# An adapter and FFN kernel with a rewritten opening: first tile in halves, flags spread by a matmul, loops unrolled

### What does this kernel compute?

```python
# layer 0, per batch: adapter
hidden = gelu(x @ down_W.T + down_b)                       # 512 -> 128
valid  = (id >= 0) & (id < 16);  idx = clip(id, 0, 15)
out    = where(valid, hidden @ expert_W[idx].T + expert_b[idx], hidden)
hidden = (out + domain_emb[idx]) @ up_W.T + up_b           # 128 -> 512
x1     = layernorm(hidden + x) * ln_gamma + ln_beta
# layer 1, per batch: FFN of the expert chosen for the batch
h = gelu(x1 @ Wi[e] + bi[e])                               # 512 -> 2048
y = layernorm(h @ Wo[e] + bo[e] + x1) * gamma[e] + beta[e] # 2048 -> 512
```

### Which lines change?

- The first tile's `xT` comes in four quarters, two k by 256 tokens each (`pair(j)`, `half(j)`), in place of four k parts of 512 tokens. ACT issues two, loads its table, then issues the other two. `first_round`, `first_down`, `first_hidden` and `first_hid_rest` handle a quarter or half; DVE takes the residuals of quarters 0 and 1, POOL those of 2 and 3, after two `add_up_bias`.
- `ids_all` is not transferred. DVE computes four flags in one row, PE multiplies a row of ones by them (1 matmul, 4 columns), DVE copies the result to `valid`.
- The expert matrix is `valid * expert` alone, split by one ACT and one DVE instruction. The identity part becomes `exp_off`, and two matmuls (`exp_off` by either part of `up_w`) are added to each `fold_product`. POOL's five instructions become one.
- The rest of the down weights moves from POOL to DVE; the expert bias of batch 0 from DVE to ACT. `down_b` travels with the expert.
- The normalisation of s = 0 and 1 is interleaved, one group at a time. PE's order puts quarters 2 and 3 behind the up products of s = 0 and 1, and transposes group 0 before the up product of group 2. Only `keep_warm` of 8 and 3 remain, both ahead of the first product.
- POOL does all four `wi_rest` before the second pair of `inverse_root`, and `add_out_bias` of tile 0 moves into chunks 1 to 4.
- `xt_round(1, 0)`, `xt_round(1, 1)` and their rests go ahead of the early gelus; tile 0's gelus read `bi` directly.
- `vec0` is issued ahead of chunk 0's weights. The loop over tiles is written out.

```diff
-WARM = (14, 1, 12, 6)
+WARM = (8, 3)
...
-        exp_off = down_raw[:, 0:A]
+        exp_raw = sb("exp_raw", [P, BATCH, A + 3])
+        down_b = exp_raw[:, 0, A + 2:A + 3]
+        exp_off = [fold_w[:, b, 1, 0:A] for b in range(BATCH)]
...
+        def fold_bank(b):
+            return ps0[:, 1, :] if b else ps_h[:, 0, :]
+        def half(j):
+            return slice(j // 2 * HALF, (j // 2 + 1) * HALF)
+        def pair(j):
+            return slice(j % 2 * 2, j % 2 * 2 + 2)
...
-        def for_tiles(eng, tile):
-            tile(0, 0, 0, 0)
-            with eng.Fori(0, (TILES - 2) // 2) as i:
-                tile(2 * i + 1, 1, i // 2, (i + 1) // 2)
-                tile(2 * i + 2, 0, (i + 1) // 2, (i + 1) // 2)
-            tile(TILES - 1, (TILES - 1) % 2, BATCH - 1, None)
+        def for_tiles(tile):
+            for t in range(TILES):
+                tile(t, t % 2, t // PER_BATCH, (t + 1) // PER_BATCH if t + 1 < TILES else None)
...
-            sp.dma_start(ids_all[:, :], ids_d[:, 0:BATCH].to_broadcast([P, BATCH])).then_inc(ids_all_landed, 16)
             sp.dma_start(up_raw, upW_d).then_inc(up_landed, 16)
...
+            sp.dma_start(vec0[:, :, :], vec0_d[:, 1:3, :].to_broadcast([P, 2, D])).then_inc(vec0_landed, 16)
             load_w(0, 0)
-            sp.dma_start(vec0[:, :, :], vec0_d[:, 1:3, :].to_broadcast([P, 2, D])).then_inc(vec0_landed, 16)
             load_w(0, 1)
...
             pool.wait_ge(valid_ready, 1)
...
+            pool.tensor_scalar(exp_off[0], ident[:, :], valid[:, 1, 0:1], None, ALU.mult).then_inc(exp_off_ready, 1)
+            def first_rest(j):
+                pool.wait_ge(xt_hi, j + 1)
+                part = x1t[1][:, :, pair(j), half(j)]
+                pool.tensor_tensor(part[:, 1], xt_raw[:, pair(j), half(j)], part[:, 0].bitcast(F32),
+                                   ALU.subtract).then_inc(xt_split, 1)
             pool.wait_ge(up_b_landed, 16)
-            for s in range(SUB):
-                add_up_bias(0, 1, s, 0)
+            add_up_bias(0, 1, 0, 0)
+            add_up_bias(0, 1, 1, 0)
+            first_rest(2)
+            first_rest(3)
             inverse_root(0, 0, 0)
+            add_up_bias(0, 1, 2, 0)
             inverse_root(0, 0, 1)
+            add_up_bias(0, 1, 3, 0)
             wi_rest(0, 0)
             wi_rest(0, 1)
+            wi_rest(0, 2)
+            wi_rest(0, 3)
             inverse_root(0, 0, 2)
             inverse_root(0, 0, 3)
-            wi_rest(0, 2)
-            wi_rest(0, 3)
             wo_rest(0, 0)
...
-            for s in range(SUB):
-                add_out_bias(0, 0, s, 0)
...
-                    if c in (1, 2, 3, 4) and not (isinstance(t, int) and t == 0):
-                        inverse_root(1, t - 1, c - 1)
+                    if c in (1, 2, 3, 4):
+                        if isinstance(t, int) and t == 0:
+                            add_out_bias(0, 0, c - 1, 0)
+                        else:
+                            inverse_root(1, t - 1, c - 1)
...
-            for k in range(KD):
-                act.dma_start(xt_raw[:, k, :], xT_d[0, :, k, :]).then_inc(xt_first[k], 16)
+            for j in (0, 1):
+                act.dma_start(xt_raw[:, pair(j), half(j)], xT_d[0, :, pair(j), half(j)]).then_inc(xt_first[j], 16)
             act.wait_ge(const_ready, 2)
             act.activation(warm[:, :], neghalf[:, :], ACT.Gelu)
+            for j in (2, 3):
+                act.dma_start(xt_raw[:, pair(j), half(j)], xT_d[0, :, pair(j), half(j)]).then_inc(xt_first[j], 16)
+            def first_round(j):
+                act.wait_ge(xt_first[j], 16)
+                act.activation(x1t[1][:, 0, pair(j), half(j)], xt_raw[:, pair(j), half(j)], ACT.Copy).then_inc(xt_hi, 1)
             def xt_round(u, k):
...
-            for k in range(KD):
-                xt_round(0, k)
+            def expert_round():
+                act.wait_ge(valid_ready, 1)
+                act.wait_ge(exp_landed[0], 16)
+                act.activation(exp_w[:, 0, :], exp_raw[:, 0, 0:A], ACT.Identity,
+                               scale=valid[:, 0, 0:1]).then_inc(exp_hi, 1)
+            def first_expert_bias():
+                act.activation(hid_b[:, :], exp_raw[:, 0, A:A + 1], ACT.Identity, scale=valid[:, 0, 0:1],
+                               bias=exp_raw[:, 0, A + 1:A + 2]).then_inc(act_step, 1)
+                act.wait_ge(act_step, 1)
+                act.activation(exp_b[:, 0, :], hid_b[:, :].to_broadcast([P, P]), ACT.Copy).then_inc(act_step, 1)
+                act.wait_ge(act_step, 2)
+                act.activation(exp_b[:, 1, :], exp_b[:, 0, :].bitcast(F32), ACT.Identity, scale=-1.0,
+                               bias=hid_b[:, :]).then_inc(exp_b_ready, 1)
+            first_round(0)
+            first_round(1)
...
-            act.wait_ge(down_landed, 16)
...
+            expert_round()
+            first_expert_bias()
+            first_hidden(0, half_hi)
             fold_round(0)
+            first_round(2)
+            first_round(3)
             wi_round(0, 0, 0)
+            first_hidden(2, hid_hi)
             wi_round(0, 0, 1)
             x1t_round(0, 0, 0)
+            wi_round(0, 0, 2)
             x1t_round(0, 1, 0)
-            for c in range(2, WI_AHEAD):
-                wi_round(0, 0, c)
+            wi_round(0, 0, 3)
...
+            xt_round(1, 0)
+            xt_round(1, 1)
...
-                    if more and c in (0, 1):
+                    if more and c in (0, 1) and not (isinstance(t, int) and t == 0 and c == 0):
...
+            is_valid, is_not = flags[:, 0:BATCH], flags[:, BATCH:2 * BATCH]
+            step(dve.tensor_scalar(is_valid, ids[:, 0, :], 0.0, None, ALU.is_ge))
+            step(dve.tensor_scalar(is_not, ids[:, 0, :], float(E0), None, ALU.is_lt))
+            step(dve.tensor_tensor(is_valid, is_valid, is_not, ALU.mult))
+            dve.tensor_scalar(is_not, is_valid, -1.0, 1.0, ALU.mult, ALU.add).then_inc(flags_ready, 1)
...
+            def first_rest(j):
+                dve.wait_ge(xt_hi, j + 1)
+                part = x1t[1][:, :, pair(j), half(j)]
+                dve.tensor_tensor(part[:, 1], xt_raw[:, pair(j), half(j)], part[:, 0].bitcast(F32),
+                                  ALU.subtract).then_inc(first_split, 1)
+            def first_hid_rest(j, ready, done):
+                dve.wait_ge(ready, 1)
+                dve.tensor_tensor(hid[:, 1, half(j)], ps0[:, j // 2, half(j)], hid[:, 0, half(j)].bitcast(F32),
+                                  ALU.subtract).then_inc(done, 1)
...
+            def expert_rest(b):
+                dve.scalar_tensor_tensor(out=exp_w[:, 1, :], in0=exp_raw[:, b, 0:A], scalar=valid[:, 0, b:b + 1],
+                                         in1=exp_w[:, 0, :].bitcast(F32), op0=ALU.mult,
+                                         op1=ALU.subtract).then_inc(exp_w_ready, 1)
             def expert_matrix(b):
...
+                dve.tensor_scalar(exp_off[b], ident[:, :], valid[:, 1, b:b + 1], None,
+                                  ALU.mult).then_inc(exp_off_ready, 1)
...
+                step(dve.tensor_scalar(exp_w[:, 0, :], exp_raw[:, b, 0:A], valid[:, 0, b:b + 1], None, ALU.mult))
+                expert_rest(b)
...
-            dve.wait_ge(ids_all_landed, 16)
...
             dve.wait_ge(down_landed, 16)
-            dve.tensor_copy(down_w[:, 0, :, :], chunks(down_raw[:, 0:D])).then_inc(down_w_hi, 1)
-            for k in range(KD):
-                xt_rest(0, k)
+            step(dve.tensor_copy(down_w[:, 0, :, :], chunks(down_raw[:, :])))
+            dve.tensor_tensor(down_w[:, 1, :, :], chunks(down_raw[:, :]), down_w[:, 0, :, :].bitcast(F32),
+                              ALU.subtract).then_inc(down_w_ready, 1)
+            dve.wait_ge(flags_spread, 1)
+            dve.tensor_copy(valid[:, 0:2, :], ps0[:, 1, 0:2 * BATCH].rearrange("p (i b) -> p i b", b=BATCH)).then_inc(valid_ready, 1)
+            first_rest(0)
+            first_rest(1)
             dve.wait_ge(up_w_hi, 1)
...
+            dve.wait_ge(exp_hi, 1)
             dve.wait_ge(valid_ready, 1)
-            expert_bias(0)
-            hid_rest(0)
+            expert_rest(0)
+            dve.wait_ge(first_split, 2)
+            dve.sem_inc(xt_split, 2)
+            first_hid_rest(0, half_hi, half_split)
             fold_rest(0)
...
             adapter_sum(0, 0, 0, acc_part(0))
+            first_stats(0)
+            first_var(0)
+            dve.wait_ge(vec0_landed, 16)
+            first_center(0)
             adapter_sum(0, 1, 0, acc_part(1))
-            dve.wait_ge(vec0_landed, 16)
-            adapter_rows(0, (0, 1), 0, acc_part)
+            first_scale(0)
+            first_stats(1)
+            first_var(1)
+            first_center(1)
+            first_hid_rest(2, hid_hi, hid_split)
+            first_scale(1)
...
+            xt_rest(1, 0)
+            xt_rest(1, 1)
...
-                    if more and c in (0, 1):
```

(70 more changed lines are left out.)

91 lines of the change are left out of this document (42 added, 49 removed).

### Where does the old version spend its time?

How to read it: one execution, slowest core, us unless ns; L and a number is a source line. 1 busy time by engine, 2 the same in 40 slices (tenths; PEclk the granted TensorE clock), 3 DMA queues, 4 the chain that set the end, 5 groups by cost and what they waited for, 6 DMA issues and landing times.

```text
span 772.6 us, 10642 instructions
## 1 busy us (share of the span) xinstructions
PE 760.2 (98%) x3418; PEld 631.2 (82%) x3418; DVE 518.7 (67%) x1064; ACT 347.8 (45%) x601; POOL 468.5 (61%) x401
## 2 busy tenths in 40 slices
PE   8999999999999999999999999999999999999996
PEld 6878888888888888888888888888888888888885
DVE  6676883788647894588837898268873788545115
ACT  3354444534445445444445344444444544443432
POOL 5766654676637756386654955548654675646434
PEclk9999999999999999999999999999999999999998
DMA  9930000220003100128211200022000110001001
GB/s 320 407 139 1 1 0 1 96 68 1 1 8 117 42 1 1 70 89 307 79 58 69 96 0 1 3 93 71 1 1 1 56 54 1 0 14 42 1 0 54
DMA packets 17049, 45.70 MB, mean 59 GB/s; under 512 B 2274, under 2 KB 2530, under 8 KB 16098
## 3 DMA queue, kind: packets, MB, share of 16 engines
q1 hardware_dynamic: 16274, 43.67, 15.8%
q10 hardware_dynamic: 720, 1.31, 0.6%
HBM read 36.59 MB, written 8.39 MB: 58 GB/s over the span
## 4 chain that ended last, share of the span: by engine, by line
PE 96%; DVE 2%; DMA 1%; ACT 0%; issue 0%; POOL 0%; ACTq 0%; POOLq 0%
PE acc L751 15%; PE acc L753 15%; PE acc L752 15%; PE ps_h L751 15%; PE ps_h L753 15%; PE ps_h L752 15%; PE ps L751 2%; PE ps L752 2%; PE ps L753 2%; DMA xt_raw<-in_xT 1%; PE ps_h L823 0%; DVE x1t L590 0%; DVE xt L525 0%; DVE rows L638 0%; ACTq L389 0%
## 5 line engine op out<-in xcount | busy, mean ns | idle before, releaser
L274 POOL TENSOR_TENSOR wi<-w_raw,wi 128x512 fp32r<-128x512 f32 x128 | 168.2, 1315 | 247.6 <-ACT wi L418 247.2
L433 ACT ACTIVATE h<-ps_h,bi_now 128x512 fp32r<-128x512 f32 x126 | 86.9, 690 | 339.3 <-PE ps_h L753 339.2
L595 DVE TENSOR_TENSOR h<-ps_h,h 128x512 fp32r<-128x512 f32 x126 | 86.8, 689 | 169.8 <-ACT ps_h L434 168.8
L752 PE MATMUL acc<-wo,h 128*128 128x512 f32 x512 | 199.2, 389 | 0.0
L753 PE MATMUL acc<-wo,h 128*128 128x512 f32 x512 | 199.2, 389 | 0.0
L751 PE MATMUL acc<-wo,h 128*128 128x512 f32 x512 | 199.2, 389 | 0.0
L751 PE MATMUL ps_h<-x1t,wi 128*128 128x512 f32 (+1 forms) x512 | 197.7, 386 | 0.4 <-DVE x1t L590 0.2
L752 PE MATMUL ps_h<-x1t,wi 128*128 128x512 f32 (+1 forms) x512 | 197.5, 386 | 0.0
L753 PE MATMUL ps_h<-x1t,wi 128*128 128x512 f32 (+1 forms) x512 | 197.5, 386 | 0.0
L280 POOL TENSOR_TENSOR wo<-w_raw,wo 128x512 fp32r<-128x512 f32 x128 | 166.2, 1299 | 7.0 <-ACT wo L424 7.0
L584 DVE STREAM_TRANSPOSE ps<-rows 32x128 f32<-32x128 f32 x448 | 144.2, 322 | 5.6
(11 more groups left out here) (129 smaller groups left out, 587.3 us busy)
## 6 DMA issues: line engine op xcount, KB each, us to landing
w_raw<-in_w SPq DMA_DIRECT2D x32, 512.0 KB, 8.4
rows<-in_x SPq DMA_DIRECT2D x32, 256.0 KB, 2.7
out<-rows SPq DMA_DIRECT2D x32, 256.0 KB, 2.0
xt_raw<-in_xT SPq DMA_DIRECT2D x7, 1024.0 KB, 4.9
vec<-in_vec SPq DMA_DIRECT2D x2, 768.0 KB, 10.8
xt_raw<-in_xT ACTq DMA_DIRECT2D x4, 256.0 KB, 6.4
vec<-in_vec SPq DMA_DIRECT2D x1, 512.0 KB, 6.8
down_raw<-in_down ACTq DMA_DIRECT2D x1, 256.5 KB, 2.8
```

Source lines behind the costliest of these rows:

```text
L274: pool.tensor_tensor(slot[:, 1], w_raw[:, c, 0, :].rearrange("p (k i) -> p k i", k=KD), slot[:, 0].bitcast(F32), ALU.subtract).then_inc(wi ...
L433: act.activation(h[:, c % H_RING, 0, :], bank, ACT.Gelu, bias=bias)
L595: dve.tensor_tensor(h[:, c % H_RING, 1, :], hidden_bank(t, c), h[:, c % H_RING, 0, :].bitcast(F32), ALU.subtract).then_inc(h_split, 1)
L752: pe.matmul(out, left[0], right[1], start=False, stop=False)
```

### What were the times without the change?

| | before |
|---|---|
| median of 3 runs | 774.4 us (774.24 to 774.51) |
| the profiled execution | 774.38 us |
| its span, first to last instruction | 772.6 us |
| PE busy | 760.2 us, 3418 matmuls |
| DVE / ACT / POOL busy | 518.7 / 347.8 / 468.5 us |
| HBM read / written | 36.59 / 8.39 MB |

### Did it help?

The kernel now needs 0.63% less time.

The changed kernel takes 769.59 us (median of 6 runs, 769.10 to 769.93), the kernel before 774.38 in the same comparison. The ratio is 0.9937, 95% interval 0.9925 to 0.9950: **faster by 4.8 us, 0.63%**. I had forecast 771.0, faster by 3.4; the range, 769.4 to 773.4, holds the result at its low end. Beside later kernels it was measured again, at 769.61. The profiled execution of the first measurement took 769.93, with a span of 768.1, as against 774.38 and 772.6: 4.45 earlier.

A forecast was written before the change was run, and what follows sets the result against it. PE is full from 45.06 to 765.90, so the opening's chain over all engines and a PE wait in tile 0 bound the gain: 2.7 + 1.1 - 0.45 = 3.35 us off 774.4, forecast 771.0, range 769.4 to 773.4.

The forecast's parts named there:

- The bound: Whole kernel: PE is busy from 45.06 to 765.90, so only the opening and PE's 0.73 us before 45.06 can give time.
- The loop: Loop over tiles written out: no order changes and PE never idles at loop ends, so cost and gain 0.
- The head: Start of the opening, load to fold: first up product at 13.3 instead of 15.21, second load kept at 7.95.
- The two groups: Opening, sums and normalisation of groups 0 and 1: both split at 23.0, against first early product at 24.58 before.
- The rest of the opening: From 23.0, early chunks and groups 2 and 3: 30.2 without handovers, 30.6 with eight at 0.05; gain 2.7 us.
- second halves: Second halves of the early products, where PE's unbroken run begins: forecast at 30.6, against 33.29 before.
- The corrections: Tile 0: PE's wait for tile 1's xT (42.57 to 45.06) shrinks by 1.1; fold_product(1)'s added matmuls lose 0.45.
- The two more products: Two matmuls added to fold_product(1) inside PE's unbroken run: 0.45 us lost.
- The clock: Opening: PE gaps of 0.9 to 1.5 us drop it to 1.2 GHz, +8.5, time 779.5; chance 0.12 shared with starved engine.
- The larger gain: Opening behind 23.0 bound by PE alone, no handover loss: 29.7, time 770.0; chance included in the forecast's 0.66.
- rival 1: Opening: the two groups not split earlier, a tight place costs 1.5 us; 32.2, time 772.7, chance 0.22.
- the last case: Clock falls in the opening or unrolled code starves an engine: chance 0.12, half of it close to the old time.

The follow-up runs named there:

- the run with the shortened list: Changed kernel with batch 1's fold at three products again and DVE's four expert-bias steps moved behind the rest of h of chunk 4; 769.23 us.
- the kernel that was to have the one shorter: Changed kernel with the issue of quarters 2 and 3 held until the first gelu is done, to queue behind the expert's load; 770.79 us.

### Why was the prediction right, step by step?

**The bound** was read rightly: the opening and the hole in tile 0, and nothing in the full run. PE's busy time fell by 3.7 us, mostly small matmuls, and 4.8 us of time went.

**The loop**: 0, shown by its own run to within 0.9 us.

**The head**: forecast first up product 13.3, measured 12.75 and 12.04 in two profiles. The step that was off is the second load: I kept 7.95, it had landed by 7.17, and by 6.2 in the other profile. I had put the load of quarters 2 and 3 behind ACT's table load; in fact ACT's queue issued them from 2.21 on while the table was loading (2.15 to 3.43). So the expert's load was not issued ahead of them, as I had it, but at 3.53, behind them. And where I called it no bound, it was the one in that trace: the fold's last releaser was the expert's rest, and the chain of waits passes through that load for 5.45 us. The flags by matmul moved the head by 0.6 or more (fold at 9.91 against 10.49), for which I had allowed at most 0.5. But by the runs above most of an earlier head is lost again at the quarters.

**The two groups**: from the first up product to the first early one, forecast 9.7, measured 9.77 (10.29 in the second trace, where the head was earlier and the quarters were the later chain; so the close agreement is in part luck). The steps agree: sum 0.70, statistics 0.70, centring 0.75, scaling 0.74, and POOL's root in time. "PE comes to the fourth quarter just as its rest ends" was right to 0.1 us (15.9; it started at 15.87), and was tighter than I made of it.

**The rest of the opening**: from the first early product to the second halves, forecast 7.2, measured 7.03. I then added 0.4 for handovers. After the head this was the largest error: rows that give starts already hold their handovers, and the rest hid behind PE. The second halves were forecast at 30.6 and came at 29.55; 0.55 of it is the head, 0.4 this surcharge, the rest 0.2 in the last stretch less 0.1 in the groups. Of the gain of 3.74, the order of weights and roots alone brings 1.84 in the old kernel (1.65 in its time), 0.16 of it by chance. Of the remainder, the flags' matmul is worth 0.9 in the new kernel's time. What the halves and the interleaving bring was not run by itself, and stays open.

**The corrections**: the hole 1.1, shown by its run. The two more products, 0.45, are shown by the run with the shortened list (0.48). Costing POOL's `add_out_bias` at nothing was right for the changed kernel, but the forecast weighed only POOL's own list. Beside it DVE's expert steps stretch to 1.25 each, and one instruction more on DVE makes PE wait 1.4.

**The rivals.** The clock did not fall in the changed kernel, in spite of gaps of 0.57, 0.72, 0.89 and 0.85 us; I had expected 0.9 to 1.5. It fell with a transfer in place of the flags' matmul, at a price of 0.8 us, far from the 8.5 that I had worked out for a clock that stays down. The Trainium skill (TensorE: Matmul & The Clock Gate, Part 1) says that activity releases the throttle and that idleness brings it back. The traces agree in direction: without the calls ahead the first products ran at 1.2 GHz, and with four more of them in the gap the clock stayed at 2.4. My forecast of what decides was wrong in place: where the clock fell, the long gap was the wait for the first load, not one behind the fold. The larger gain (770.0, PE alone behind 23.0) is the nearest in time, but its mechanism holds only in part. Its own sum gives 770.1: 3.59 + 1.1 - 0.45 = 4.24 from 774.4. And the stretch from the first early product to the second halves took 7.03, between the 6.7 of PE alone and the 7.2 of the forecast, with DVE's last rest ending just ahead of 29.55. That the second halves came at 29.55 and not at 29.7 is due to the first early product, at 22.52 and not at 23.0. The chances don't add up as written either: half of rival 1 and half of the last case give 0.17 for the same time and 0.77 for faster, not 0.12 and 0.80.

### What carries over to other kernels?

In an opening, follow two chains and not one: what bound this kernel after the change was whichever of two parallel chains of loads came later, and in the kernel that was to have the one shorter, the other had grown. Before moving work onto VectorE beside a GpSimd that never pauses, count instructions and not elements: here a one-column VectorE operation took as long as a whole GpSimd instruction (1.25 and 1.29 us). And look first for an engine that waits in program order ahead of work that is ready; two moved lines gave a third of the whole gain.

### What did the runs show of the hardware that I had not expected?

- ACT's DMA issues run beside its table load: issues from 2.21, table load from 2.15 for 1.28 us.
- The granted clock fell to 1.2 GHz where no gap was longer than 1.44 us (one of 1.44, a down product at the upper level, one of 0.41), and stayed at 2.4 GHz over one of 1.42 us in the kernel before.
- At the start of an execution the granted clock reads 1.00 while matmuls stand at the distances of the lower level: 0.213 for the small ones ahead of 5 us in the kernel before, 0.21 for halves in the kernel without `keep_warm`. Where it reads 0.54, halves stand 0.21 apart as well.
- With POOL running without a pause, VectorE operations of 128x1 took 1.22 to 1.25 us. In the kernel before, with POOL idle from 57.80 to 59.89, the three steps of that list that fell into the pause took 0.16 to 0.29.
- Between two profiled executions of the same kernel the second quarter's load landed about 1 us apart (7.17, and by 6.2), and the time hardly moved (769.93 and 769.74).
